# GpSimd's extra jobs moved behind its three fixed products in each step of a recurrent scan

### What does this kernel compute?

```python
x = x + _layernorm(attn(_layernorm(x), ...))
x = x + _layernorm(ffn(_layernorm(x), ...))

# attn: silu(x @ W_in.T), projections to k, v, beta, q and router logits, then 512 steps of
def step(S, inp):                       # S: (8, 4, 32, 32)
    logits_t, k_t, v_t, beta_t, q_t = inp
    # sm = softmax(logits), uw = its two largest, renormalised, kn = k / |k|
    retrieved = jnp.einsum('bnij,bnj->bni', S, kn)
    delta = v_t - retrieved
    outer = delta[..., :, None] * kn[..., None, :]
    S_upd = jnp.tanh(beta_t[..., None] * S + outer)
    S_new = (1.0 - w) * S + w * S_upd
    Sq = jnp.einsum('bnij,bj->bni', S_new, q_t)
    block_out = Sq * (Sq * jax.nn.sigmoid(Sq))
    out_t = jnp.einsum('bn,bnd->bd', sm, block_out)
    return (S_new, out_t)
# ffn: h = silu(x w1) * (x w2); h = gelu(h h1); h = gelu(h h2); h w3, with scales
```

### Which lines change?

In `pool_steps` the call of `pool_between` moves from between the two `decay` products to the end of the step, behind `state_q`. What the jobs compute, their steps and their waits are the same; GpSimd meets them later in its program.

```diff
@@ pool_steps
                     decay(0, s, v)
-                    pool_between(s, k)
                     decay(1, s, v)
 
                     if s % GR == 1:
@@
                     if s or some(k):
                         state_q((s - 1) % CH, v)
+                    pool_between(s, k)
```

### What did one profiled run look like?

One profiled execution on the slowest core, in us unless ns is written; L12 is line 12 of the kernel. 1 busy time (PEld: TensorE's weight loads), 2 busy tenths in 40 slices (PEclk: granted clock), 3 DMA queues, 4 the chain that ended last, 5 costly groups with the idle time before them and its releaser, 6 DMA issues.

```text
span 1462.0 us, 23647 instructions
## 1 busy us (share of the span) xinstructions
PE 835.2 (57%) x4296; PEld 725.6 (50%) x4296; DVE 1269.5 (87%) x5751; ACT 881.0 (60%) x2714; POOL 902.8 (62%) x1875
## 2 busy tenths in 40 slices
PE   6412223476646756575646656565656666565686
PEld 3212223465545645465645645455645556455675
DVE  5379999999989898989989898989989898989920
ACT  4335566666656566656656566756656565656632
POOL 3226667666666666666766666666766666666721
PEclk9855666787878777787868777787868777787899
DMA  5950000000000000000000000000000000000000
GB/s 102 176 101 15 19 15 17 5 17 19 15 22 15 22 15 22 10 9 19 15 22 15 22 15 22 15 4 18 15 22 15 22 15 22 15 5 18 1 8 8
DMA packets 48397, 34.67 MB, mean 24 GB/s; under 512 B 23072, under 2 KB 36640, under 8 KB 48288
## 3 DMA queue, kind: packets, MB, share of 16 engines
q1 hardware_dynamic: 48288, 33.72, 9.6%
HBM read 24.80 MB, written 4.72 MB: 20 GB/s over the span
## 4 chain that ended last, share of the span: by engine, by line
DVE 39%; issue 24%; POOL 17%; PE 15%; ACT 3%; DMA 2%; POOLq 1%; SPq 0%; DVEq 0%; ACTq 0%
DVE region L896 10%; DVE region L917 10%; POOL region L468 8%; PE PS L1131 6%; DVE PS L908 6%; DVE region L889 6%; PE PS L1162 5%; POOL region L461 5%; DVE PS L901 4%; POOL region L534 2%; ACT region L662 1%; DMA beta_all<-region 1%; DVE region L940 1%; POOL region L529 1%; DMA region<-x_dram 1%
## 5 line engine op out<-in xcount | busy, mean ns | idle before, releaser
L468 POOL TENSOR_TENSOR region<-region 128x128 f32<-128x128 f32 x1024 | 417.5, 408 | 431.6 <-DVE region L917 431.3
L631 ACT ACTIVATE PS<-PS 128x128 f32<-128x128 f32 x1024 | 267.0, 262 | 423.9 <-DVE PS L908 417.0
L626 ACT ACTIVATE region<-region 128x128 f32<-128x128 f32 x1024 | 409.2, 400 | 38.6 <-DVE region L917 38.4
L461 POOL TENSOR_TENSOR region<-region 128x256 f32<-128x256 f32 x512 | 376.5, 735 | 1.0 <-DVE region L917 1.0
L1119 PE MATMUL PS<-region,ident 128*128 128x128 f32 x2048 | 291.1, 314 | 119.2 <-POOL region L461 119.2
L1162 PE MATMUL PS<-region,h 128*128 128x256 f32 x1024 | 258.6, 410 | 170.2 <-POOL region L534 156.2
L917 DVE SCALAR_TENSOR_TENSOR region<-PS,region 128x128 f32<-128x128 f32 x1024 | 351.2, 343 | 3.9 <-ACT PS L631 3.7
L1119 PEld LDWEIGHTS PS<-region,ident 128*128 128x128 f32 x2048 | 288.7, 230 | 129.3 <-POOL region L461 76.2
L889 DVE TENSOR_TENSOR region<-region,PS 128x128 f32<-128x128 f32 x1024 | 287.6, 281 | 67.3 <-issue 55.5
L1162 PEld LDWEIGHTS PS<-region,h 128*128 128x128 f32 x1024 | 204.1, 206 | 220.2 <-POOL region L534 167.6
L908 DVE TENSOR_TENSOR PS<-PS,region 128x128 f32<-128x128 f32 x1024 | 299.3, 292 | 13.9 <-DVE PS L901 0.2
(11 more groups left out here) (100 smaller groups left out, 631.7 us busy)
## 6 DMA issues: line engine op xcount, KB each, us to landing
region<-kn_scratch SPq DMA_DIRECT2D x32, 256.0 KB
region<-q_scratch SPq DMA_DIRECT2D x32, 256.0 KB
region<-x_dram SPq DMA_DIRECT2D x8, 256.0 KB, 3.2
v_all<-region SPq DMA_DIRECT2D x8, 256.0 KB, 7.6
beta_all<-region SPq DMA_DIRECT2D x8, 256.0 KB, 5.7
kn_scratch<-region SPq DMA_DIRECT2D x4, 512.0 KB, 5.8
region<-x_dram SPq DMA_DIRECT2D x32, 64.0 KB
out_dram<-region SPq DMA_DIRECT2D x32, 64.0 KB
```

The costliest lines, as they stand in the source:

```text
L461: nc.gpsimd.tensor_tensor(Pq[slot // GR][:, :, slot % GR, :].rearrange("p j i -> p i j"), S[:, slot % SR], q_ring[:, slot].unsqueeze(1).to ...
L468: nc.gpsimd.tensor_tensor(bS[:, HALF[h]], S[:, (s - 1) % SR, HALF[h]], beta_ring[:, HALF[h], s].unsqueeze(2).to_broadcast([P, HI, N]), ALU ...
L626: nc.scalar.activation(G[:, HALF[h]], S[:, (s - 1) % SR, HALF[h]], ACT.Copy, scale=w_ring[:, 1, s:s + 1]).then_inc(G_ready[h], 1)
L631: nc.scalar.activation(U[h], pre[h], ACT.Tanh).then_inc(U_ready[h], 1)
```

### How long did it take before?

| | |
|---|---|
| time, median of 3 runs | 1462.86 us (1462.78 to 1463.45) |
| the profiled execution's own time | 1463.8 us |
| its span | 1462.0 us |
| VectorE (DVE) busy | 1269.5 us, 87% |
| GpSimd (POOL) busy | 902.8 us, 62% |
| ScalarE (ACT) busy | 881.0 us, 60% |
| TensorE (PE) busy | 835.2 us, 57% |

### What happened to the run time?

The edit cost 5.6% of the run time.

| | before | changed |
|---|---|---|
| time, median | 1463.15 us (4 runs) | 1545.61 us (1545.09 to 1547.13, 4 runs) |
| ratio | | 1.0562, 95% interval 1.0544 to 1.058 |
| profiled span | 1462.0 us | 1545.3 us |
| POOL share of the chain that ended last | 17% | 34% |
| DVE share of that chain | 39% | 25% |

The account below looks back on a forecast made before the run. VectorE was taken to bound the scan, with no spare time. Costs of 6.5 us a pass, less perhaps 0.4 covered by its own jobs, gave 85 us over fourteen passes, plus 3 for the second: 1551 us, range 1515 to 1578.

Parts of the forecast that it names:

- The hole between the decays: GpSimd's 0.90 us wait for VectorE's blend between its decay products; a 0.73 us gate product there costs almost nothing.
- Length less 0.2 us: Ahead of the next step's half-0 decay, each moved job delays VectorE by its length less 0.2 us.
- Three gate products: Gate products ahead of the next half-0 decay: 0.5 us each, 1.5 us per pass of 32 steps.
- The three powers: Powers with their small second products, ahead of the next half-0 decay: 0.7 us each, 2.1 us per pass.
- the copies: Ring copies ahead of the next half-0 decay, short beside the slack: 0.3 us per pass.
- The first residual sum: First residual sum ahead of the next half-0 decay: delays VectorE 0.5 us per pass.
- The fourth gate product: Behind the readout product it starts 2.1 us later, holding ScalarE's first GELU and the blend's tanh by as much.
- The final sum: Sum at the end of a pass: falls into the loop's own pause and costs nothing.
- the second: The second pass of the scan, with fewer jobs: adds 3 us to the fourteen passes' 85 us.

### Why was the prediction right in its sum, and wrong in two of its steps?

**Main cause.** The change costs 82.5 us because GpSimd's extra jobs now stand between the readout product of one step and the half-0 decay of the next. VectorE needs that decay about 0.2 us after it used to be ready. Ahead of the addition that reads it VectorE is idle 70.0 us more in the changed kernel, with 115 waits of 0.42 to 0.96 us. Four products a pass, of 0.62 us each, that nobody reads, put in the same place of the kernel before, made 28.6 us of waits (64 of 0.45 us) and a kernel 26 us longer; so for this part it is the place that costs, not what the job hands on, and VectorE had next to no idle time in a step with which to make it good. A further 25.1 us do come from what the jobs hand on: the blend waits for a tanh behind a GELU that TensorE, late with the gate products, holds up. And 13.0 us come back at the loop's end.

**The hole between the decays (right).** The prediction said that the jobs had been free in the 0.90 us in which GpSimd waits for VectorE's blend between its two decays. The powers show it: moved alone they raised the idle time ahead of the addition by 31.1 us, nearly the full 32.1 us of the new waits, so they had cost almost nothing where they were.

**Length less 0.2 us (right).** Three gate products were put at 0.5 us each and wait 0.54, 0.55 and 0.43 us in a pass of the changed kernel. The three powers were put at 0.7 us each and cost 0.96 us (with a ring copy ahead of it in the same step; 0.81 us without it, so the copies, put at 0.3 us a pass, cost some 0.15), 0.57 us (where VectorE has a job of its own at that point) and 0.79 us. The first residual sum was put at 0.5 us and costs 0.55 us. Moved alone, the four gate products cost 48 us and the three powers 36 us.

**The fourth gate product (its wait right, that it acts alone wrong).** The prediction put 2.1 us a pass on the fourth gate product, which comes that much later to TensorE and so holds ScalarE's first GELU and the tanh that VectorE's blend needs. The wait is there: 1.91 us a pass against 0.17 us, 25.1 us more in all, where 14 passes of 2.1 us would be 29. The decay behind the fourth product is late besides, by 0.55 us a pass, which the prediction left out. In the changed kernel the fourth product does come last: TensorE's hidden layer waits 0.66 us for it. But it is not alone. With it put back between the decays the kernel still took 1540.5 us, and the blend still waited, 2.11 us a pass. With the third put back as well it took 1512.4 us, and the wait was 0.31 us. What was overlooked is that the hidden layer's matmuls start on the third product, which is 2.2 us later too. The first block of them ran for 3.9 us without a break at a granted clock of 0.50, so the third product alone holds the GELU nearly as long: with only the fourth put back, the GELU came 3.87 us behind the third's end, against 4.18 us in the changed kernel. In the kernel before, both paths also ended at nearly the same time: the matmuls waited only 0.35 us for the fourth product. The price was about right, since the fourth comes last when all are late; but the fourth is not the only cause of the wait: the third product is nearly enough for it too.

**The final sum (missed).** The prediction said that the sum of step 31 falls into the pause at the loop's end and costs nothing. It does better: with it moved alone the kernel takes 1455.4 us, 8 us less than before, with the pause 2.68 to 2.89 us a turn in place of 3.77 to 3.84. In the changed kernel that gives back 13.0 us. The pause is VectorE's, after the last instruction of a pass. One of each, with the store of the final sum ahead of it (L889 is VectorE's first product behind the pause), first before, then changed:

```profile
817.48 1.43 SPq L359 DMA_DIRECT2D out_dram<-region  x2
...
821.98 0.29 DVE L889 TENSOR_TENSOR region<-region,PS 128x128 f32<-128x128 f32 x1 [3.78 <-issue]
```

```profile
862.92 1.43 SPq L359 DMA_DIRECT2D out_dram<-region  x2
...
864.42 0.29 DVE L889 TENSOR_TENSOR region<-region,PS 128x128 f32<-128x128 f32 x1 [2.77 <-issue]
```

In the kernel before the store goes out 0.7 us ahead of the pause and moves data in the middle of it; in the changed kernel it goes out 1.3 us into the pause, and its data begin to move some 0.2 us before VectorE resumes. Windows from 0.8 us into the pause before, and from 1.3 us into it in the changed kernel (us of the window; busy us and instructions of PE, PEld, DVE, ACT, POOL; clock; DMA share; GB/s):

```profile
819.00:820.00 1.00, 1.00 (x3) 0.77 (x3) 0.00 (x0) 0.00 (x0) 0.00 (x0) 0.50 0.26 74
820.00:821.00 1.00, 1.00 (x4) 0.76 (x3) 0.00 (x0) 0.00 (x0) 0.00 (x0) 0.50 0.19 47
```

```profile
863.00:864.00 1.00, 1.00 (x4) 0.75 (x3) 0.00 (x0) 0.00 (x0) 0.09 (x1) 0.50 0.00 0
864.00:864.20 0.20, 0.20 (x2) 0.20 (x1) 0.00 (x0) 0.00 (x0) 0.00 (x0) 0.50 0.01 3
864.20:864.40 0.20, 0.20 (x2) 0.11 (x2) 0.00 (x0) 0.00 (x0) 0.00 (x0) 0.50 0.21 46
```

That moving the sum shortens the pause is shown. That it does so because the store no longer runs beside the fetch of VectorE's code is argued from these windows; a store moved by itself was not tried. The Trainium skill, "Runtime: NRT & Kernel Launch", section "Instruction fetch mechanics", says that a taken branch to code outside the engine's small window makes it fetch that code by DMA before it goes on. The trace agrees as far as it goes: 13 of the 14 pauses stand at the 13 turns of the loop, the other ahead of the scan's first product, and nothing that the profile shows releases them.

**The sum.** Forecast: 85 us for 14 passes and 3 us for the second, 1551 us. Measured: 70.0 us at the addition, 25.1 us at the blend, 13.0 us given back at the loop's end, 1545.6 us. The forecast was 5 us high. Without the part that came back at the loop's end its terms would have been 8 us low, so that it came this near is in part luck: two things that it left out, the late decay behind the fourth product (0.55 us a pass, 8 us) and the 13.0 us, worked against each other.

**A rival that the traces rule out.** GpSimd's products now overlap other instructions of VectorE, which could have made these longer. The Trainium skill, "SBUF — State Buffer", section "Who interferes with whom", says that a VectorE instruction with two inputs in SBUF contends with a GpSimd instruction that reads SBUF. That is no part of this slowdown: VectorE's products take 280 ns in the mean against 281 before, its additions 292 against 292 and its blends 342 against 343, all three with one of their two inputs in PSUM, and a readout product of VectorE with both in SBUF (L933) 370 against 372. All of the difference is waiting. Whether an overlap makes an instruction with two inputs in SBUF longer is not shown either way, as none was moved against GpSimd's by itself.

### What carries over to other kernels?

An engine that is 62% busy still has fixed places in its order where it has no time: ask of each place which instruction comes next on that engine, who waits for it, and how long before its use it ends. Extra work belongs where the engine waits for the bottleneck (here 0.90 us between the decays), not ahead of what the bottleneck waits for (here 0.2 us). Where a reader takes several inputs one after the other, look at which of them it starts on as well as which comes last, and if a loop pauses at its turn, see what runs at that time, transfers too: here one job, the final sum, was better off by 8 us in the new place, though why is argued and not shown.

### What did the runs show of the hardware that was not expected?

VectorE's pause at the loop's turn is not a fixed cost. It was 3.77 to 3.86 us at the 13 turns of the kernel before and of those with only the powers or only the gate products late or with the four unread products, and 2.7 to 3.0 us in every kernel in which the final sum came behind the readout product.

A gain there does not all arrive. With the final sum alone moved the pauses gave 14.3 us and the time fell by 8 us. VectorE waited 4.9 us more for the output projection and 1.8 us more for the tanh. TensorE's clock differs from stretch to stretch, and the same 32 matmuls of the projection took from 5.20 us (mean granted clock 0.72) to 6.79 us (0.54) in the 14 passes of the changed kernel's loop, where they took 6.03 to 6.07 us (0.62) in those of before; behind the scan they took 3.73 us at 1.00. What makes the clock differ from pass to pass was not followed up.
